# Early-fusion block: key and value weights loaded first, all tiles projected with centred weights, orders of TensorE and of the tail changed

## What was changed

- The weights of keys and values are loaded first, ahead of the token network's. Their mean is multiplied out before the first hidden product, both halves are centred at once, and all tiles use the centred weights; the rows with the mean's part are gone.
- The bias row is spread with a product over 128 rows of which 127 are zero (cleared by VectorE before the load) in place of one row. The filler products are 11, 6 and 4 blocks in place of 3 and 5.
- Chunk 0 and chunk 1 are projected before or beside their energies; tile 2 is projected into the bank of the sums, ahead of their first use, and VectorE takes the chunk's steps in another order.
- At the end of the key phase the sums of the text tile, U1's mean and the scores of tile 7 go ahead of the key sums, and the queries' second half ahead of the key sums of tile 6.
- The attention's reciprocals are spread within VectorE's transpose (its input is a broadcast view) in place of a copy on ScalarE, and the two halves are done one after the other.
- The output product's first half is done for the text tile too before the second halves. The text tile's part of p and of the root get banks of their own, so that their copies and products are done in two pieces, and the statistics of the two image tiles are taken together.

```diff
...
-RAW_TILES = [0, 1]
 CHUNK_TILES = [[0, 1], [2, 3], [4, 5], [6, 7]]
...
-ROTATION = [("kv", 0), ("kv", 1), ("kv", 2), ("kv", 3), ("h", 2), ("h", 3), ("kv", 4), ("kv", 5), ("mean", 1), ("txt", 8),
+ROTATION = [("kv", 0), ("kv", 1), ("kv", 3), ("h", 2), ("h", 3), ("kv", 4), ("kv", 5), ("mean", 1), ("txt", 8),
     ("q", 0), ("q", 1), ("kv", 6), ("kv", 7)]
...
-PROJECTED = [e for e in ROTATION if e[0] in ("kv", "txt", "q")]
+PROJECTED = [("kv", 0), ("kv", 1), ("kv", 2), ("kv", 3), ("kv", 4), ("kv", 5), ("txt", 8), ("q", 0), ("q", 1), ("kv", 6), ("kv", 7)]
 READY_OF = {e: i + 1 for i, e in enumerate(PROJECTED)}
...
 def rotation_bank(e):
-    return USE_OF[e] % 2
+    return SUM_BANK if e == ("kv", 2) else USE_OF[e] % 2
...
+    sp.dma_start(kvw[:], kv_w).then_inc(kv_in, 16)
     sp.dma_start(tokw[:], tok_w).then_inc(tok_in, 16)
     load_cols(0)
-    sp.dma_start(kvw[:], kv_w).then_inc(kv_in, 16)
     load_rows(0)
...
     sum_k(8)
-    for t in range(TILES2):
-        r = ROWS2[t]
-        pool.wait_ge(var2_ready, t + 1)
-        nc.gpsimd.tensor_tensor(rs2[0:r, t:t + 1], ve2[0:r, t:t + 1], mhalf[0:r, 0:1], ALU.pow).then_inc(rstd2_ready, 1)
+    def rstd2(r, cols, done):
+        pool.wait_ge(var2_ready, done)
+        nc.gpsimd.tensor_tensor(rs2[0:r, cols], ve2[0:r, cols], mhalf[0:r, 0:cols.stop - cols.start], ALU.pow).then_inc(rstd2_ready, 1)
+
+    rstd2(P, slice(0, 2), 1)
+    rstd2(OWN_TXT, slice(2, 3), 2)
     for t in range(TILES2):
...
     act.dma_start(ids[:], ids_in_dram).then_inc(ids_in, 16)
-    act.dma_start(brow[:], kv_b).then_inc(row_in, 16)
+    act.wait_ge(row_cleared, 1)
+    act.dma_start(brow[0:1, :], kv_b).then_inc(row_in, 16)
     act.dma_start(idn[:], ident).then_inc(idn_in, 16)
...
+    spread_bias()
     act.wait_ge(tok_in, 16)
...
     exp_logits(0)
-    spread_bias()
     act.wait_ge(orf_in, 16)
...
-    def spread(hh):
-
-        act.wait_ge(rec_ready, hh + 1)
-        nc.scalar.activation(den[:, hh, :].rearrange("p (n d) -> p n d", d=DK),
-                             rec[:, hh].rearrange("p n (i o) -> p (n i) o", o=1).to_broadcast([P, 2 * NB, DK]), ACT.Copy).then_inc(spread_ready, 1)
-
     place_sums(0, 1, kvs_den_ready)
     place_sums(1, 0, kvs_num_ready)
-    spread(0)
-    spread(1)
-
     nc.scalar.activation(warm[:, 1:2], warm[:, 0:1], ACT.Gelu_apprx_tanh)
...
+    def copy_p(cols, source, done):
+        act.wait_ge(p_done, done)
+        nc.scalar.activation(p_raw[:, cols], source, ACT.Copy).then_inc(p_copied, 1)
+
     copy_y(0)
     copy_y(1)
+    copy_y(2)
     place_y(0)
-    copy_y(2)
     place_y(1)
     place_y(2)
-    act.wait_ge(p_done, 1)
-    nc.scalar.activation(p_raw[:], ps[:, P_BANK, 0:N2], ACT.Copy).then_inc(p_copied, 1)
+    copy_p(IMG_COLS, ps[:, P_BANK, IMG_COLS], 1)
+    copy_p(TXT_COLS, p_txt, 2)
     act.wait_ge(rest_in, 16)
...
+    nc.vector.memset(brow[:], 0.0).then_inc(row_cleared, 1)
     f, c0, ok, le = (idf[:, i:i + 1] for i in range(4))
...
-    def mean_rows():
-
-        cols = chunk_cols(0)
-        dve.wait_ge(bias_ready, 1)
-        dve.wait_ge(mean_done, 1)
-        then(nc.vector.scalar_tensor_tensor(out=mean_part[:], in0=mv[:, cols, 0], scalar=-float(D), in1=sc[:, cols], op0=ALU.mult, op1=ALU.mult))
-        for g in RAW_TILES:
-            ins = nc.vector.scalar_tensor_tensor(out=mean_row[:, g, :], in0=ps[:, MEAN_BANK, 0:2 * D], scalar=mean_part[:, g:g + 1], in1=bkv[:],
-                                                 op0=ALU.mult, op1=ALU.add)
-        then(ins)
-
     def project(e):
...
         if kind == "kv":
-            ins = nc.vector.scalar_tensor_tensor(out=kvt[:, g, :], in0=ps[:, bank, 0:2 * D], scalar=sc[:, g:g + 1],
-                                                 in1=mean_row[:, g, :] if g in RAW_TILES else bkv[:], op0=ALU.mult, op1=ALU.add)
+            if g == 0:
+                dve.wait_ge(bias_ready, 1)
+            ins = nc.vector.scalar_tensor_tensor(out=kvt[:, g, :], in0=ps[:, bank, 0:2 * D], scalar=sc[:, g:g + 1], in1=bkv[:],
+                                                 op0=ALU.mult, op1=ALU.add)
         elif kind == "q":
...
     add_halves(wkv_sum, wkv_raw, kv_in, wkv_added)
+    centre(0)
+    centre(1)
     logits(0)
...
     scales(0)
-    centre(0)
+    image_statistics(1)
     scaled(0)
-    mean_rows()
+    logits(1)
     project(("kv", 0))
-    project(("kv", 1))
-    centre(1)
-    image_statistics(1)
-    logits(1)
     weights(1)
     scales(1)
+    project(("kv", 1))
     scaled(1)
...
         after(hh)
-        nc.vector.reciprocal(rec[:, hh], dent[:, hh, :].rearrange("p (n i d) -> p n i d", i=2, d=DK)[:, :, :, 0]).then_inc(rec_ready, 1)
+        step(hh, nc.vector.reciprocal(rec[:, hh], dent[:, hh, :].rearrange("p (n i d) -> p n i d", i=2, d=DK)[:, :, :, 0]))
     def turn_back(hh):
-        dve.wait_ge(spread_ready, hh + 1)
-        step(hh, nc.vector.transpose(rden[:, hh, :], den[:, hh, :]))
+        after(hh)
+        step(hh, nc.vector.transpose(rden[:, hh, :].rearrange("p (n d) -> p n d", d=DK),
+                                     rec[:, hh].rearrange("p n (i o) -> p (n i) o", o=1).to_broadcast([P, 2 * NB, DK])))
...
     invert(0)
+    turn_back(0)
+    attend(0)
     turn_den(1)
     invert(1)
-    turn_back(0)
-    attend(0)
     turn_back(1)
...
-    def statistics2(t):
-        dve.wait_ge(y_copied, t + 1)
-        then(nc.vector.bn_stats(st2[rows2(t), t, :], y2[rows2(t), t, :]))
-        then(nc.vector.bn_aggr(mv2[rows2(t), t, :], st2[rows2(t), t, :]))
-        nc.vector.tensor_scalar(ve2[rows2(t), t:t + 1], mv2[rows2(t), t, 1:2], NORM_EPS, None, ALU.add).then_inc(var2_ready, 1)
-
-    statistics2(0)
-    statistics2(1)
-    statistics2(2)
-
-    dve.wait_ge(p_copied, 1)
-    dve.wait_ge(root_done, 1)
-    nc.vector.tensor_tensor(pr[:], ps[:, ROOT_BANK, 0:N2], p_raw[:], ALU.mult).then_inc(pr_ready, 1)
+    def statistics2(tiles):
+        r, cols = rows2(tiles[0]), slice(tiles[0], tiles[-1] + 1)
+        for t in tiles:
+            dve.wait_ge(y_copied, t + 1)
+            ins = nc.vector.bn_stats(st2[r, t, :], y2[r, t, :])
+        then(ins)
+        for t in tiles:
+            ins = nc.vector.bn_aggr(mv2[r, t, :], st2[r, t, :])
+        then(ins)
+        nc.vector.tensor_scalar(ve2[r, cols], mv2[r, cols, 1], NORM_EPS, None, ALU.add).then_inc(var2_ready, 1)
+
+    statistics2([0, 1])
+    statistics2([2])
+
+    def scale_p(cols, root, done):
+        dve.wait_ge(p_copied, done)
+        dve.wait_ge(root_done, done)
+        nc.vector.tensor_tensor(pr[:, cols], root, p_raw[:, cols], ALU.mult).then_inc(pr_ready, 1)
+
+    scale_p(IMG_COLS, ps[:, ROOT_BANK, IMG_COLS], 1)
+    scale_p(TXT_COLS, root_txt, 2)
...
         pe.wait_ge(row_in, 16)
-        nc.tensor.matmul(ps[:, BIAS_BANK, 0:2 * D], ones[0:1, :], brow[0:1, :], start=True, stop=True).then_inc(bias_done, 1)
+        nc.tensor.matmul(ps[:, BIAS_BANK, 0:2 * D], ones[:], brow[:], start=True, stop=True).then_inc(bias_done, 1)
...
-        if USE_OF[e] < 2:
+        if e == ("kv", 2) or USE_OF[e] < 2:
             return
...
         for k in range(KD):
-            if g in RAW_TILES:
-                pe.wait_ge(kv_in, 16)
-            else:
-                pe.wait_ge(centred, KD)
-            w = wkv_raw if g in RAW_TILES else wkv
-            ins = nc.tensor.matmul(ps[:, rotation_bank(e), 0:2 * D], halves(xT_chunk(CHUNK_OF[g]))[:, k, tile_cols(g)], w[:, k, :],
+            pe.wait_ge(centred, k + 1)
+            ins = nc.tensor.matmul(ps[:, rotation_bank(e), 0:2 * D], halves(xT_chunk(CHUNK_OF[g]))[:, k, tile_cols(g)], wkv[:, k, :],
                                    start=k == 0, stop=k == KD - 1)
...
             ins.then_inc(ksum_done, 1)
     pe.wait_ge(ones_set, 1)
-    keep_busy(3 * P)
+    keep_busy(11 * P)
     spread_bias()
-    keep_busy(5 * P)
-    hidden(0)
-    energies(0)
-    project(0)
+    keep_busy(6 * P)
     pe.wait_ge(warm_set, 1)
     mean_of(wkv_sum, wkv_added, ps[:, MEAN_BANK, 0:2 * D]).then_inc(mean_done, 1)
+    keep_busy(4 * P)
+    hidden(0)
+    project(0)
+    energies(0)
     hidden(1)
     project(1)
     energies(1)
+    project(2)
     pe.wait_ge(idn_in, 16)
+    turn(0)
     hidden(2)
-    turn(0)
-    project(2)
     turn(1)
     project(3)
     score(0)
...
     turn(7)
     sums(4)
     sums(5)
-    sums(8)
     def residual(t):
         pe.wait_ge(hb_ready, t + 1)
         nc.tensor.matmul(ps[:, R_BANK[t], 0:D], idn[:], hb[:, t, :], start=True, stop=False, skip_group_check=True)
     score(6)
+    sums(8)
+    u1_mean()
+    score(7)
     pe.wait_ge(ksum_ready, len(POOLED))
     key_sums(ksum, P, True, False)
-    u1_mean()
-    score(7)
     sums(6)
+    qproj(1)
     key_sums(kphi[:, slot(6)], P, False, False)
-    qproj(1)
     key_sums(kphi[:, slot(7)], P, False, True)
     sums(7)
...
     project_out(1, 0)
+    project_out(2, 0)
     project_out(0, 1)
     project_out(1, 1)
-    project_out(2, 0)
     project_out(2, 1)
...
         for k in range(KD):
```

(28 more changed lines are left out.)

## The program it belongs to

```python
def reference(x, x_txt, ...):           # x (2, 1, 1024, 256), x_txt (2, 32)
    e = tanh(x @ W1 + b1) @ W2 + b2     # one energy for each row
    w = softmax(e, axis=1)              # axis 1 has length 1
    h = concat([(x * w).sum(axis=1), emb[x_txt]], axis=1)       # (2, 1056, 256)
    n = layernorm(h)
    q, k, v = split16(n @ Wq.T + bq), split16(n @ Wk.T + bk), split16(n @ Wv.T + bv)
    phi = lambda z: (exp(z @ orf.T / 16**0.25 - (z*z).sum(-1) / (2 * 16**0.5)) + 1e-6) / 8
    kv, ksum = einsum("bhlm,bhld->bhmd", phi(k), v), phi(k).sum(axis=2)
    att = einsum("bhlm,bhmd->bhld", phi(q), kv) / einsum("bhlm,bhm->bhl", phi(q), ksum)
    h = h + merge(att) @ Wo.T + bo
    n = layernorm(h)
    return h + gelu(n @ U1 @ V1 + b1) @ U2 @ V2 + b2            # U1 (256, 64), V1 (64, 1024)
```

## The kernel as it stood

| | us |
|---|---|
| time of the kernel, median of 3 runs | 84.22 (83.44 to 85.41) |
| time of the profiled execution | 83.55 |
| its span, slowest core (core 1) | 81.5 |
| spans of the other cores | 79.4 to 80.1 |
| PE busy | 72.0 (88%) |
| DVE busy | 35.1 (43%) |
| ACT busy | 30.1 (37%) |
| POOL busy | 28.3 (35%) |

### One profiled run, no edit

One profiled execution on the slowest core, in us unless ns is written; L12 is line 12 of the kernel. 1 busy time (PEld: TensorE's weight loads), 2 busy tenths in 40 slices (PEclk: granted clock), 3 DMA queues, 4 the chain that ended last, 5 costly groups with the idle time before them and its releaser, 6 DMA issues.

```text
span 81.5 us, 1817 instructions; the slowest of 8 cores (79.4 to 81.5 us)
## 1 busy us (share of the span) xinstructions
PE 72.0 (88%) x736; PEld 46.9 (58%) x736; DVE 35.1 (43%) x119; ACT 30.1 (37%) x57; POOL 28.3 (35%) x39
## 2 busy tenths in 40 slices
PE   5799699968997999998999999939998999979870
PEld 5349256534367767474775747707664576966350
DVE  0300359897591479833720313502008866420160
ACT  0700231201623735055056544550435385329400
POOL 7000002100350032099999999960000002780000
PEclk9999999999999999999999999985899999999999
DMA  0999889999501000000000000000000000000003
GB/s 4 179 252 185 76 216 347 339 380 300 225 26 56 4 0 8 0 0 0 0 8 0 0 0 0 8 4 0 0 8 0 0 0 0 0 0 8 0 0 133
DMA packets 2810, 5.64 MB, mean 69 GB/s; under 512 B 457, under 2 KB 1233, under 8 KB 2674
## 3 DMA queue, kind: packets, MB, share of 16 engines
q1 hardware_dynamic: 2464, 5.32, 23.9%
q0 software_dynamic: 48, 0.13, 0.6%
q10 hardware_dynamic: 290, 0.07, 0.5%
HBM read 5.25 MB, written 0.27 MB: 68 GB/s over the span
## 4 chain that ended last, share of the span: by engine, by line
PE 40%; POOL 21%; DVE 16%; issue 12%; ACT 4%; DMA 2%; ACTq 0%; POOLq 0%; DVEq 0%
POOL ksum L378 14%; PE ps L850 5%; PE ps L1090 3%; PE ps L1139 3%; PE ps L792 3%; POOL rs L361 3%; PE ps L796 3%; PE ps L1135 3%; DMA brow<-in_kv_b 2%; PE ps L1058 2%; ACT kphi L465 2%; POOL hbx L384 2%; PE ps L941 2%; PE ps L811 2%; PE ps L974 2%
## 5 line engine op out<-in xcount | busy, mean ns | idle before, releaser
L465 ACT ACTIVATE kphi<-ps 128x1024 f32<-128x1024 f32 (+1 forms) x9 | 9.2, 1028 | 17.5 <-PE ps L946 17.5
L361 POOL TENSOR_TENSOR rs<-vw,mhalf 128x2 f32<-128x2 f32 (+1 forms) x5 | 3.4, 674 | 28.4 <-DVE vw L618 28.4
L850 PE MATMUL ps<-wkv,xT 128*128 128x512 f32 x24 | 11.7, 608 | 0.8 <-DVE wkv L571 0.8
L378 POOL TENSOR_TENSOR ksum<-ksum,kphi 128x1024 f32<-128x1024 f32 (+1 forms) x5 | 11.2, 2230 | 0.6
L642 DVE SCALAR_TENSOR_TENSOR kvt<-ps,sc,bkv 128x512 f32<-128x512 f32 x6 | 4.4, 748 | 6.5 <-PE ps L850 5.4
L411 POOL TENSOR_TENSOR rs<-ve,mhalf 128x1 f32<-128x1 f32 (+1 forms) x3 | 1.7, 560 | 15.0 <-DVE ve L766 15.0
L941 PE MATMUL ps<-orf,ks 32*128 32x128 f32 x128 | 6.3, 316 | 0.6 <-ACT kphi L465 0.6
L850 PEld LDWEIGHTS ps<-wkv,xT 128*128 128x128 f32 x24 | 4.2, 189 | 4.3 <-issue 3.1
L941 PEld LDWEIGHTS ps<-orf,ks 32*128 32x128 f32 x128 | 4.7, 201 | 3.2 <-issue 2.3
L946 PE MATMUL ps<-orfw,ksq 32*128 32x128 f32 x128 | 5.3, 283 | 0.0
L811 PE MATMUL ps<-xT,tokw 128*128 128x256 f32 x16 | 5.2, 454 | 0.0
(11 more groups left out here) (139 smaller groups left out, 124.8 us busy)
## 6 DMA issues: line engine op xcount, KB each, us to landing
restw<-in_rest_w SPq DMA_DIRECT2D x1, 1220.0 KB, 11.2
xT<-in_xcol SPq DMA_DIRECT2D x4, 256.0 KB, 7.9
xh<-in_xrow SPq DMA_DIRECT2D x4, 256.0 KB, 7.7
kvw<-in_kv_w SPq DMA_DIRECT2D x1, 512.0 KB, 6.6
qryw<-in_qry_w SPq DMA_DIRECT2D x1, 384.0 KB, 7.6
outw<-in_out_w SPq DMA_DIRECT2D x1, 384.0 KB, 8.8
out<-res SPq DMA_DIRECT2D x2, 128.0 KB
tokw<-in_tok_w SPq DMA_DIRECT2D x1, 129.5 KB, 2.8
```

What stands on the lines that cost most here:

```text
L361: nc.gpsimd.tensor_tensor(rs[:, cols], vw[:, 1, cols], mhalf[:, cols], ALU.pow).then_inc(rstd_ready, 1)
L378: nc.gpsimd.tensor_tensor(ksum[0:r], a, kphi[0:r, slot(g), :, :, 0:P], ALU.add).then_inc(ksum_ready, 2 if before == 1 else 1)
L465: nc.scalar.activation(by_pair, ps[0:r, S_BANK:S_BANK + PPH, 0:KD * P].rearrange("p j (k m) -> p j k m", k=KD), ACT.Exp).then_inc(phi_read ...
L850: ins = nc.tensor.matmul(ps[:, rotation_bank(e), 0:2 * D], halves(xT_chunk(CHUNK_OF[g]))[:, k, tile_cols(g)], w[:, k, :], start=k == 0, st ...
```

## On the chip

Faster: a run takes 3.7% less time than it did.

| | before | after |
|---|---|---|
| time, median | 84.22 us (83.44 to 85.41) | 80.82 us (80.61 to 81.25) |
| ratio of the times, 95% interval | | 0.963 (0.955 to 0.971) |
| time of the profiled execution | 83.55 us | 80.77 us |
| its spans, eight cores | 79.4 to 81.5 us | 77.3 to 78.6 us |
| granted clock | 0.979 on core 1, 1.0 on the others | 1.0 on all |

The kernel is 3.4 us faster by the medians. Ratios and their intervals use only executions within about 1.5% of a kernel's fastest, medians use all. In the profiled executions the slowest core gained 2.9 us, but the median of the eight cores only 1.8 (79.75 to 78.0). A change in work or order alone would give all cores about the same; something else made the slowest one slow.

A forecast was written before the change was run, and what follows sets the result against it. The prediction saw one long chain across engines, changed at its start, key phase end and tail. Terms of +0.3, -1.8, -0.4 and -0.8 summed to -2.7 us, 84.22 to 81.5, range 80.2 to 83.4.

The forecast's parts named there:

- The start: Start of the kernel, up to the first scores: 0.2 us earlier to 0.9 later, taken as 0.3 us later.
- the key phase: End of the key phase: tile 7's scores start near 54.1 in place of 56.08; slowest core gains about 1.8 us.
- the tail: After the attention: output products give about 0.4 us, earlier p steps and shared statistics 0.8 us.
- the strongest way to a slower kernel: Start: fillers and the key and value weights' wait delay first scores over 3.5 us, 85.2 us; slower given 0.07.
- the price of the fillers: Start: thirteen more filler blocks cost up to 6.5 us, about 3 at twice the pace, partly in time already lost.
- the 1.3 called sure: End of the key phase: only 1.3 us of gain is sure for cores other than the slowest.
- The clock after the wait for GpSimd: Key phase, core 1 (clock 0.979): matmuls slow after the idle stretch, so 0.5 us more gain beyond 2.0 there.
- the output products: Tail: 2.83 us in twelve passes, ending behind tile 2's; its first half moved ahead saves about 0.4 us.
- norm and p: Tail: p's copy and product start early on the image columns, two tiles' statistics share steps; 0.8 us saved.

## Afterwards

### Why the prediction was right in its total and wrong in its parts

The time was forecast at 81.5 us, 2.7 less than before, and came out at 80.82, 3.4 less, inside the range. That the total came so near is luck in good part. The start was forecast as 0.3 us of loss and gave 2.1 of gain; the key phase and the tail were forecast as 1.8 and 1.2 us of gain and gave 0.8 and 0.5 on each core. An error of 2.4 us one way met 1.7 us the other way. The measured parts, 2.1 + 0.8 + 0.5, add up to the 3.4 us measured.

**The main cause of the gain.** TensorE's clock woke late on some of the eight cores in nearly every execution of the kernel before, and no longer does. On such a core the first projection of keys and values took 3.5 to 3.8 us in place of 1.96 and the first scores came about 2 us later (seen in the traces of three kernels that have the old start, on 9 of 24 cores, whose spans are about 2 us above their neighbours'). In 22 of 23 executions of the kernel before at least one core had a span of 80.9 us or more without any clock loss in the records, 72 of 184 spans in all; in the changed kernel none of 32 was above 79.1. The metric is the slowest core, so one late core is enough. The one execution of the kernel before in which no core was late and no clock fell took 82.29 us, 1.9 less than its median of 84.19. Put alone into the kernel before, the unbroken fillers with the bias product over 128 rows took it from 84.19 to 81.69 us, with no late core in 32 spans. The same fillers with the bias product over one row gave 85.61 us, with 6 late cores in 32 spans, so the fillers are not enough without the wide product. Taking both out of the changed kernel gave 83.24 in place of 80.82 us, but for another reason: in its traced execution every core stood idle for 2.15 to 3.15 us until the bias row landed, and none had the slow first projection.

**The start: wrong sign.** The prediction took the start as 0.3 us later and named its delay as the strongest way to a slower kernel (first scores over 3.5 us later, 85.2 us; with its other terms 3.5 us give 84.7, and 85.2 takes 4.0). With the new start alone the kernel was 2.1 us faster (82.15). The step that failed is the price of the fillers: they were costed as work in the way (13 more blocks at 0.2 to 0.5 us), and not as what decides the pace of all that follows up to about 15 us. For a core that wakes in time the forecast of 0.3 us later was fair: the median of the eight first scores was 22.4 us before, 22.6 with the new start alone and 22.1 in the changed kernel. The rest of the new start (loads, early mean, centred weights, ten more blocks) cost time: with fillers and bias product alone the first scores came at 21.2 us, 1.4 earlier than with the whole new start, and the time was 0.5 us less (81.69 and 82.15). Whether the changed kernel would gain from dropping that rest was not tried.

**The key phase: right mechanism, too large.** The forecast was 1.8 us on the slowest core; the new order alone gave 1.2 us (83.03). On every core it gave 0.8 us, not the 1.3 called sure: tile 7's scores did start 1.2 us earlier after tile 6's exponential, but the key sums of tile 6, moved behind the queries' product, put 0.4 us back between that product and the first transposed sum (6.29 us in place of 7.07 for the whole stretch).

**The clock after the wait for GpSimd: seen, mispriced.** The prediction read the slow matmuls of core 1 behind its idle stretch as what made it the slowest, and counted on the slowest core to gain more than the others by losing them (1.8 us against 1.3). With that gap filled by products of ones, the fallen clock was gone (none of 96 spans, 26 of 184 before), and the time stayed (ratio 1.001, 0.997 to 1.005). Core 1 paid 1.5 us for the clock (8.61 us in place of 7.07 in that stretch; the prediction's 2.5 on this core and 1.3 on the others make it 1.2), but in nearly every execution another core, woken late, ended as late. One profiled execution showed one of the two causes; the other was not on its cores.

**The tail: less than half.** Forecast 1.2 us (0.4 for the output products, 0.8 for norm and p), measured alone 0.55 us, and 0.48 in every core's trace, from 9.75 to 9.27 us. The output products still took 2.85 us: the second half of the attention ended 0.3 us later after the first normaliser, and the output's end gained 0.17. From the end of the output products to the first up product 0.31 us went (3.77 to 3.46). In the changed kernel TensorE works there without a break from the first low-rank product (66.89 us on core 0) to the last product that spreads the root (69.06), and p is multiplied only from 69.05 on; that this work, and not the copies of p, sets the limit is read from the trace and was not tried alone.

By the Trainium skill, "TensorE: Matmul & The Clock Gate", Part 1, "the default state is throttled, and activity releases the throttle", and the moment of release moves by half a microsecond either way from run to run. The runs agree with the first: on one core of the changed kernel the first 22 filler passes took 0.23 us each and the twelve behind the bias product 0.13. The second is too narrow here: with the same instructions one core had its fast pace at the first projection at 10.2 us and another only at about 15.

### What to carry to other kernels

When a program runs on many cores, read the spans of all of them over several executions: a cost that takes two cores in five is met in nearly every execution, and repairing a cost that takes another core gives nothing until the first is gone. At the start, keep TensorE in unbroken full-height products until real work follows, and widen a product of one row with zeros there (that is shown for this kernel's one product, in fp32); judge it by the duration of a known matmul (here four passes of 512 columns, in 1.96 or 3.76 us), not by the clock column alone. Behind an engine on the path, put work that doesn't depend on it, but count what you move behind the next step too.

### What the hardware showed that was not expected

- A product of one row, in the middle of unbroken full-height ones, left 6 of 32 cores (8 in each of four executions) late, the three of them that were traced slow until about 17 us; with 127 zero rows added none of 32 was (85.61 and 81.69 us).
- The recorded granted clock read 1.00 while passes took twice as long (3.76 and 1.96 us for the same four, close to the ratio of TensorE's two levels, 1.2 and 2.4 GHz). The fall after the wait for GpSimd was recorded, as 0.50.
- A sparse stretch that ended in 1.37 us of idle was followed by about 3 us at 0.50 on some cores only (a clock of 0.979 over the span in 26 of 184), with the same instructions on all.
